# Every third injected input of half 0 is made on VectorE from a copy of B in PSUM

## What was changed

In steps with `s % 3 == 2`, GpSimd leaves out its multiplication for half 0. In such a step ScalarE copies the row of B into `ps_a` and writes the decay of half 0 into a new SBUF tile `a_first` with two slots. VectorE multiplies in `ps_a`, waits for its own result, and runs the recurrence with the decay from SBUF and the input from PSUM. The ring `dbu` counts only the steps that GpSimd still makes.

```diff
+    BOTH = 3
...
+        a_first = sb("a_first", [P, 2, CH])
...
+        def on_vector(s):
+            return s % BOTH == BOTH - 1
+
+        def made_before(s):
+            return s // BOTH
+
+        def injected_before(s):
+            return s - s // BOTH
...
-                    if s >= AHEAD:
-                        pool.wait_ge(h0_ready, s - AHEAD + 1)
-                    pool.tensor_tensor(dbu[:, s % AHEAD, :], pair_at(s, 0, 1), rows[:, s % ROWS, 0, :], ALU.mult).then_inc(dbu0_ready, 1)
+                    i = injected_before(s)
+                    if i >= AHEAD:
+                        pool.wait_ge(h0_ready, (i - AHEAD) // (BOTH - 1) * BOTH + (i - AHEAD) % (BOTH - 1) + 1)
+                    pool.tensor_tensor(dbu[:, i % AHEAD, :], pair_at(s, 0, 1), rows[:, s % ROWS, 0, :], ALU.mult).then_inc(dbu0_ready, 1)
...
-                    if s + 2 < STEPS:
+                    if s + 2 < STEPS and not on_vector(s + 2):
                         inject(s + 2)
...
-                    act.activation(ps_a[:, 0:CH], pair_at(s, 0, 0), ACT.Exp, scale=w["A"][:, k, 0, n:n + 1]).then_inc(a0_ready, 1)
+                    if on_vector(s):
+                        act.wait_ge(rows_loaded[s % ROWS], 16 * (s // ROWS + 1))
+                        act.copy(ps_a[:, 0:CH], rows[:, s % ROWS, 0, :]).then_inc(b0_ready, 1)
+                        out = a_first[:, made_before(s) % 2, :]
+                    else:
+                        out = ps_a[:, 0:CH]
+                    act.activation(out, pair_at(s, 0, 0), ACT.Exp, scale=w["A"][:, k, 0, n:n + 1]).then_inc(a0_ready, 1)
...
+                    if on_vector(s):
+                        dve.wait_ge(b0_ready, made_before(s) + 1)
+                        if n == 0:
+                            dve.wait_ge(pair_loaded[q % 2], 16 * (q // 2 + 1))
+                        dve.tensor_tensor(ps_a[:, 0:CH], pair_at(s, 0, 1), ps_a[:, 0:CH], ALU.mult).then_inc(dbu0_made, 1)
+                        dve.wait_ge(dbu0_made, made_before(s) + 1)
+                        decay, input_ = a_first[:, made_before(s) % 2, order], ps_a[:, 0:CH][:, order]
+                    else:
+                        dve.wait_ge(dbu0_ready, injected_before(s) + 1)
+                        decay, input_ = ps_a[:, 0:CH][:, order], dbu[:, injected_before(s) % AHEAD, order]
                     dve.wait_ge(a0_ready, s + 1)
-                    dve.wait_ge(dbu0_ready, s + 1)
...
-                    dve.tensor_tensor_scan(h[:, s % HIDDEN, 0, order], ps_a[:, 0:CH][:, order], dbu[:, s % AHEAD, order],
+                    dve.tensor_tensor_scan(h[:, s % HIDDEN, 0, order], decay, input_,
```

More of the change, by code:

```diff
@@ L649, in scan_stage @@
         a0_ready, a1_ready, b_ready, saved = sem("a0_ready"), sem("a1_ready"), sem("b_ready"), sem("saved")
+        b0_ready, dbu0_made = sem("b0_ready"), sem("dbu0_made")
         dbu0_ready, dbu1_ready, h0_ready, h1_ready = sem("dbu0_ready"), sem("dbu1_ready"), sem("h0_ready"), sem("h1_ready")
@@ L672, in load_pair @@
                         sync.wait_ge(dbu1_ready, (q - 1) * NST)
-                        sync.wait_ge(dbu0_ready, (q - 1) * NST)
+                        sync.wait_ge(dbu0_ready, injected_before((q - 1) * NST))
                         sync.wait_ge(a1_ready, (q - 1) * NST)
```

## The program it belongs to

```python
def selective_scan(u, delta, A, Bs, Cs, Dskip, delta_bias):
    delta = jax.nn.softplus(delta + delta_bias[None, :, :, None])
    dbu = delta * u

    def step(hst, inp):
        d_l, dbu_l, b_l, c_l = inp
        hst = jnp.exp(d_l[..., None] * A) * hst + dbu_l[..., None] * b_l[:, :, None, :]
        y = jnp.einsum('bkdn,bkn->bkd', hst, c_l)
        return (hst, y)
    ...
```

## The kernel as it stood

| what | before |
|---|---|
| time, median of 3 runs | 13331.79 us |
| time of the profiled execution | 13332.64 us |
| its span | 13331.0 us |
| busy over the span: PE / DVE / ACT / POOL | 71% / 67% / 38% / 57% |
| POOL in the scan: L699, L707, L713, x1024 each | 1962.9, 1957.6, 1948.4 us |
| DVE in the scan: L778, x1024 | 980.0 us, 957 ns each |
| ACT in the scan: L723, L729, L735, x1024 each | 918, 933, 817 ns each |
| ACT state copy L749, x768 | 188 ns each (median) |
| granted TensorE clock, whole span | 0.805 |
| busy in 400 to 600 us: PE / DVE / ACT / POOL | 137.44 / 168.89 / 100.58 / 200.00 us |

### Profiler output for the unedited kernel

One profiled execution on the slowest core, in us unless ns is written; L12 is line 12 of the kernel. 1 busy time (PEld: TensorE's weight loads), 2 busy tenths in 40 slices (PEclk: granted clock), 3 DMA queues, 4 the chain that ended last, 5 costly groups with the idle time before them and its releaser, 6 DMA issues. The chain is left out here.

```text
span 13331.0 us, 112258 instructions
## 1 busy us (share of the span) xinstructions
PE 9413.4 (71%) x30176; PEld 5450.6 (41%) x30176; DVE 8946.8 (67%) x8957; ACT 5060.9 (38%) x8340; POOL 7597.1 (57%) x4324
## 2 busy tenths in 40 slices
PE   5666665666666666666667999798898986535355
PEld 2333332333323333233337999555555564212122
DVE  6888867888678886688872111273635444887878
ACT  3555434554345543455540000455564631121211
POOL 5999939999489996699980000000101004573844
PEclk6888867888778888688888999898988975656566
DMA  3444414444144442344430000000000021000000
GB/s 122 168 163 168 164 75 176 163 168 169 73 172 166 167 169 102 140 169 167 169 138 31 0 0 0 25 7 5 13 0 13 0 68 52 4 8 12 0 12 5
DMA packets 211020, 1140.92 MB, mean 86 GB/s; under 512 B 23674, under 2 KB 31810, under 8 KB 198187
## 3 DMA queue, kind: packets, MB, share of 16 engines
q1 hardware_dynamic: 210602, 1136.40, 23.3%
HBM read 998.23 MB, written 138.08 MB: 85 GB/s over the span
## 5 line engine op out<-in xcount | busy, mean ns | idle before, releaser
L806 PE MATMUL sc_ps_y<-sc_g,ident 128*128 128x512 f32 (+1 forms) x4096 | 1945.3, 606 | 1551.7 <-POOL sc_g L713 1331.2
L800 PE MATMUL sc_ps_y<-sc_g,ident 128*128 128x512 f32 (+1 forms) x4096 | 1975.2, 613 | 334.1 <-POOL sc_g L707 299.0
L699 POOL TENSOR_TENSOR sc_dbu<-sc_pair,sc_rows 128x784 f32<-128x784 f32 x1024 | 1962.9, 1917 | 73.4 <-DMA sc_rows<-scan_rows 73.4
L707 POOL TENSOR_TENSOR sc_g<-sc_h,sc_rows 128x784 f32<-128x784 f32 x1024 | 1957.6, 1912 | 0.0
L713 POOL TENSOR_TENSOR sc_g<-sc_h,sc_rows 128x784 f32<-128x784 f32 x1024 | 1948.4, 1903 | 0.0
L806 PEld LDWEIGHTS sc_ps_y<-sc_g,ident 128*128 128x128 f32 x4096 | 794.7, 213 | 2609.8 <-POOL sc_g L713 1752.8
L773 DVE TENSOR_TENSOR_SCAN sc_h<-sc_ps_a,sc_state,sc_dbu 128x784 f32<-128x784 f32 x768 | 1419.1, 1848 | 486.8 <-POOL sc_dbu L699 475.1
L723 ACT ACTIVATE sc_ps_a<-sc_pair,w_A 128x784 f32<-128x784 f32 x1024 | 940.2, 918 | 1690.2 <-DVE sc_h L773 1549.1
L800 PEld LDWEIGHTS sc_ps_y<-sc_g,ident 128*128 128x128 f32 x4096 | 907.5, 237 | 1405.0 <-issue 681.2
L787 DVE TENSOR_TENSOR_SCAN sc_h<-sc_a,sc_state,sc_ps_b 128x784 f32<-128x784 f32 x768 | 1418.2, 1847 | 62.5 <-issue 1.8
L735 ACT COPY sc_ps_b<-sc_rows 128x784 f32<-128x784 f32 x1024 | 836.4, 817 | 1207.0 <-DVE sc_h L787 1202.9
(11 more groups left out here) (292 smaller groups left out, 15208.9 us busy)
## 6 DMA issues: line engine op xcount, KB each, us to landing
sc_rows<-scan_rows SPq DMA_DIRECT2D x1024, 784.0 KB, 4.0
scan_steps<-pr_pair SPq DMA_DIRECT2D x128, 784.0 KB, 3.3
sc_pair<-scan_steps SPq DMA_DIRECT2D x64, 1568.0 KB, 7.7
ex_up<-in_w SPq DMA_DIRECT2D x16, 1024.0 KB, 4.9
ex_down<-in_w SPq DMA_DIRECT2D x16, 1024.0 KB, 5.3
xb<-in_x SPq DMA_DIRECT2D x8, 1568.0 KB, 6.9
scan_rows<-pr_xd SPq DMA_DIRECT2D x16, 392.0 KB, 5.7
x_after_layer<-so_res SPq DMA_DIRECT2D x28, 224.0 KB, 1.9
```

The source lines that it names most:

```text
L699: pool.tensor_tensor(dbu[:, s % AHEAD, :], pair_at(s, 0, 1), rows[:, s % ROWS, 0, :], ALU.mult).then_inc(dbu0_ready, 1)
L707: pool.tensor_tensor(g[:, s % PRODS, 0, :], h[:, s % HIDDEN, 0, :], rows[:, s % ROWS, 1, :], ALU.mult).then_inc(g0_ready, 1)
L800: m = pe.matmul(ps_y[:, 0, lo:hi], w["ident"][:, :], g[:, s % PRODS, 0, lo:hi], start=(n == 0), stop=(n == NST - 1))
L806: m = pe.matmul(ps_y[:, 1, lo:hi], w["ident"][:, :], g[:, s % PRODS, 1, lo:hi], start=(n == 0), stop=(n == NST - 1))
```

## Forecast, written ahead of the run

GpSimd was taken to bound the scan at 5.405 us per step; with VectorE then the bound, three steps fall from 16.2 to 15.3 us, about 320 us over 1024 steps: 13332 - 320 = 13012 us, predicted 13010, range 12945 to 13085 us.

## On the chip

Change in run time: -3.3%.

The changed kernel takes 12891.55 us (median of 4 runs, 12884.87 to 12894.02) against 13332.57 us in the same comparison; the ratio is 0.9668, 95% interval 0.9651 to 0.9684. That is 441 us less. The forecast was 320 us less, with a range down to 12945 us.

What follows compares the result with a forecast made beforehand.

Steps and rivals of the forecast that it cites:

- VectorE becomes the bound: In the scan, VectorE needs 15.3 us for three steps, GpSimd 14.4 us, so VectorE sets the pace.
- ScalarE's copy is hidden: In every third scan step, ScalarE's extra 0.82 us copy should fit while VectorE is busy 2.8 us with half 1.
- The strongest rival: In the scan, VectorE stands still for ScalarE's late copy and decay: 949 against 681 us, near 13600 us; slower 0.03.
- The step that failed: VectorE's scan step without waiting for input: 4.57 us, with additions to y and their waits about 4.74 us.
- the waits beside them: VectorE's waits beside the additions to y; together they bring its step from 4.57 to about 4.74 us.
- second reading: VectorE's waits for GpSimd's injected input in the scan: 144.0 us in 188 waits, about 0.65 us per step.
- The product's price: VectorE's added multiplication in every third step: 1.05 us with the wait for its own result, taken from its twin.
- the two engines' operations do not lengthen each other: Unspoken in the scan's sum: GpSimd's operations stay 1.80 us each, and VectorE's step 4.74 us, side by side.

## Afterwards

### Why the direction was right and the size was not

**The main cause.** Before the change GpSimd set the pace of the scan with three multiplications per step, 5.405 us, while VectorE alone would need 4.65 us. Taking one of nine GpSimd operations from three steps brings it to 14.4 us, below the 3 x 4.65 + 0.99 = 14.94 us that VectorE needs with the new product, so VectorE sets the pace: 4.975 us per step. Over 1024 steps that is 1024 x (5.405 - 4.975) = 440 us, against a measured gain of 441 us. (The pace after is a count of whole steps, good to some 25 us in such a product, so the closeness is in part luck.) With GpSimd's multiplication put back beside VectorE's, the kernel took 13336.87 us, a ratio of 0.9999 to the kernel before. This shows the cause: the relief of GpSimd, not the copy on ScalarE or the new place of the decay.

**That VectorE becomes the bound** was forecast, and held. A second, needless multiplication on VectorE in each third step made the changed kernel 343 us slower, 1.01 us for each of 340: nothing of it was hidden.

**That ScalarE's copy is hidden** held too: in the step shown, the copy ended at 1002.24 us, the decay at 1003.12 us, and VectorE came to the product at 1004.12 us. The strongest rival, in which VectorE stands still for the copy and the decay and the time ends near 13600 us, did not occur: the profile shows 0.0 us of waiting before 67 products.

**The step that failed is VectorE's own time per step.** The prediction took 4.74 us: 4.57 us from one undisturbed step, and 0.17 us for the additions to y and "the waits beside them". With GpSimd's injected inputs left out but for three steps per scan, VectorE went at 4.65 us per step and the kernel took 12554.81 us, where 4.74 us would have given 12651 us. Over 1024 steps the 0.09 us are 92 us of the 120 us that the forecast fell short (96 us by the two times). Two parts make them up:

- The additions cost 0.125 us per step, not 0.17: leaving 120 of them out of that run saved 118.8 us, 0.99 us each. The prediction charged their whole recorded length, 1.3 us on average, and a wait on top. The timeline after the change shows why that is too much: the recurrence waits for the product before it in any case, and the addition fills that wait. With an addition between, the two stand 937.78 - 935.40 = 2.38 us apart, where they stand 1.04 us apart without one (1001.31 to 1002.35 us): 1.34 us for an addition of 1.60 us. Of the 0.26 us between, 0.18 us are the wait that it fills (it starts 0.86 us behind the product, not 1.04), and 0.08 us are its record running on into the next one. The short form of the addition, 0.96 us on record, adds 0.70 us by the same working (1015.98 to 1017.72 us).

```profile
935.40 0.96 DVE L806 TENSOR_TENSOR sc_ps_b<-sc_pair,sc_ps_b 128x784 f32<-128x784 f32 x1
936.26 1.60 DVE L778 TENSOR_TENSOR y<-y,sc_ps_y 128x784 f32<-128x784 f32 x1
937.78 1.84 DVE L815 TENSOR_TENSOR_SCAN sc_h<-sc_a,sc_state,sc_ps_b 128x784 f32<-128x784 f32 x1
...
1001.31 0.95 DVE L806 TENSOR_TENSOR sc_ps_b<-sc_pair,sc_ps_b 128x784 f32<-128x784 f32 x1
1002.35 1.84 DVE L815 TENSOR_TENSOR_SCAN sc_h<-sc_a,sc_state,sc_ps_b 128x784 f32<-128x784 f32 x1
...
1015.98 0.96 DVE L806 TENSOR_TENSOR sc_ps_b<-sc_pair,sc_ps_b 128x784 f32<-128x784 f32 x1
1016.84 0.96 DVE L778 TENSOR_TENSOR y<-y,sc_ps_y 128x784 f32<-128x784 f32 x1
1017.72 1.84 DVE L815 TENSOR_TENSOR_SCAN sc_h<-sc_a,sc_state,sc_ps_b 128x784 f32<-128x784 f32 x1
```

- The 4.57 us was one step of a later chunk. Without additions the mean of all steps in 400 to 1400 us is 4.525 us. The larger part of the 0.045 us between them is in the first chunk, a quarter of all steps, where no state is carried in: there a step goes from one recurrence of half 0 to the next in 4.43 us, and in the later chunks in 4.55 us (medians of the run without the additions). The records of the recurrences are shorter by as much, 1763 ns against 1825 (half 0) and 1785 against 1846 (half 1). A quarter of 0.12 us is 0.03 us; beside that, the one step took 0.02 us more than the median of its kind.

The prediction had a second reading that seemed to bear out its 4.74 us: VectorE's waits, 0.65 us per step, which leave 4.755 of the 5.405 us. But such a wait is only the gap between two records, and VectorE's records run on past the next start. In the kernel before, undisturbed recurrences start 1006.60 - 1004.84 = 1.76 us apart. The one at 1011.88 us has a gap of 0.65 us before it, from the end of the record ahead of it, yet it starts 2.49 us behind the one at 1009.39 us: 0.73 us were lost. So the gaps hid some of VectorE's slack, which by the two paces was 5.405 - 4.65 = 0.755 us per step.

```profile
1004.84 1.85 DVE L787 TENSOR_TENSOR_SCAN sc_h<-sc_a,sc_state,sc_ps_b 128x784 f32<-128x784 f32 x1
1006.60 1.82 DVE L773 TENSOR_TENSOR_SCAN sc_h<-sc_ps_a,sc_state,sc_dbu 128x784 f32<-128x784 f32 x1
...
1009.39 1.85 DVE L787 TENSOR_TENSOR_SCAN sc_h<-sc_a,sc_state,sc_ps_b 128x784 f32<-128x784 f32 x1
1011.88 1.85 DVE L773 TENSOR_TENSOR_SCAN sc_h<-sc_ps_a,sc_state,sc_dbu 128x784 f32<-128x784 f32 x1 [0.65 <-POOL sc_dbu L699]
```

**The product's price was a little high.** The prediction took 1.05 us, the distance from start to start of its twin in half 1. The new one stands 0.99 us before its recurrence, and the changed kernel took 12891.55 - 12554.81 = 337 us more than the one in which VectorE goes at its own pace without the product, 0.99 us for each of 340. Over 340 products the 0.06 us are another 20 us. The two corrections together, 92 + 20 = 112 us, account for most of the 120 us. The remaining 8 us are smaller than the interval of the ratio, which is some 22 us either way.

**That the two engines' operations do not lengthen each other** was taken for granted in the sum, and holds here: GpSimd's operations begin 1.80 us apart after the change (1001.53 to 1003.33 us) as before, while VectorE runs beside it with almost no gap. The Trainium skill, "SBUF — State Buffer", section "Who interferes with whom", says that a VectorE instruction with at most one SBUF input, outside the two-port modes, does not contend with GpSimd. The trace agrees for this kernel: the new product and its recurrence each read one tensor of 784 elements from SBUF and the other from PSUM (the recurrence also the carried state, one number per partition), and the 1.80 us stayed. No run here put both inputs of an operation of VectorE in the scan into SBUF.

### What to carry to other kernels

When work moves from the engine that bounds a loop to one that waits, the new pace is the other engine's own time without its waits; measure it by taking the awaited work away (here 4.65 us per step, 0.09 us less than one step and the recorded additions gave). Take operations, and waits too, from start to start, not by recorded lengths or by the gaps between records, and look at what an added operation fills: one that falls into a wait for the engine's own result costs less than its record. Average over all kinds of steps (first chunk, later chunk, with and without the extra additions) before multiplying by a thousand.

### What the runs showed of the hardware

- On VectorE an operation that waits for the result of the multiplication ahead of it begins 0.99 to 1.05 us after that one's start (1004.12 to 1005.11 us after the change, 1008.34 to 1009.39 us before it), and one that doesn't wait for it 0.86 us after (935.40 to 936.26 us). The Trainium skill, "VectorE: DVE Perf Modes", section "The DRAIN you can't avoid", gives a measurement of copies in which a semaphore after each cost nothing extra. Here, with a multiplication of 784 float32 elements per partition, the two differ by 0.13 to 0.19 us; the operations behind it are not the same ones, so the share of the wait alone was not isolated.
- The recorded length of a GpSimd operation says little of its pace. In the run in which GpSimd kept all its work the mean record of the injected input was 2169 ns, in the trace before the change 1846 ns, and both took the same 5.40 us for three operations.
- TensorE's mean granted clock in 400 to 1400 us was 0.88 of its upper level, 2.4 GHz, after the change, 0.94 with GpSimd's injected inputs left out, and 1.00 with the additions to y left out as well. With the additions, TensorE waited for them (48.7 and 39.0 us after the change, 64.3 and 34.3 us without the injected inputs); with the additions gone these waits are absent, and the clock stayed at 2.4 GHz. The clock does not follow the sum of these waits: of the two runs with additions, the one with more of them, 98.6 against 87.7 us, has the higher clock. VectorE set the pace in all three, so no time is put down to the clock here.

The first row below is the injected input on GpSimd in the run in which it kept all its work. The next three are the busy times after the change, with the injected inputs left out, and with the additions left out as well (the granted clock stands behind the five engines). The last two are waits of TensorE in the kernel after. All are from 400 to 1400 us.

```profile
L711 POOL TENSOR_TENSOR sc_dbu<-sc_pair,sc_rows 128x784 f32<-128x784 f32 x185 | 401.2, 2169 | 0.0
```

```profile
400.00:1400.00 1000.00, 694.39 (x1606) 321.49 (x1604) 980.92 (x693) 593.78 (x840) 970.39 (x535) 0.88 0.49 181
400.00:1400.00 1000.00, 696.94 (x1720) 316.91 (x1720) 982.54 (x672) 580.53 (x814) 784.18 (x431) 0.94 0.53 194
400.00:1400.00 1000.00, 699.11 (x1766) 299.03 (x1767) 979.62 (x663) 595.65 (x831) 805.85 (x442) 1.00 0.54 198
```

```profile
PE sc_ps_y L828 <- DVE y L778: 48.7, 11, 6.3
PE sc_ps_y L834 <- DVE y L778: 39.0, 12, 4.8
```
